# A graph kernel on one core: the steps from a quad's sum to its output rows, moved to other blocks, and a second sum buffer

### Which function is being tuned?

```python
def _L1_gnn_ref(weight, review_feat, attn, cj, ci, prob_w, review_score_w, review_w, src_idx, dst_idx):
    pa = sigmoid(review_feat @ prob_w.T)            # one gate per edge
    ra = sigmoid(review_feat @ review_score_w.T)    # another
    rf = review_feat @ review_w.T                   # 64 x 64 projection
    m = (weight[src_idx] * pa + rf * (ra * attn[:, None])) * cj[src_idx]
    h = segment_sum(m, dst_idx, num_segments=6250)
    return h * ci
...
x = x + _L1_gnn_ref(h, edge_attr_64, edge_weight, node_vec1, node_vec1_n2, ..., src, dst)
```

### Which lines change?

The steps are put at other blocks. `m` is the number of the block in its quad, 0 to 3; the table gives for the sum of quad q the block in whose code the step stands.

| Step | Engine | before | after |
|---|---|---|---|
| `copy_window` | ACT | q+1, m=2 | q+1, m=3 |
| `turn_window` | PE | q+1, m=2 | q+1, m=3 |
| `copy_turned` | ACT | q+1, m=3 | q+2, m=2 |
| `project_window` | PE | q+1, m=3 | q+2, m=2 |
| `finish_rows` | DVE | q+2, m=1 | q+3, m=1 |
| `match_carry` (for quad q+1) | DVE | q+1, m=2 | q+1, m=3 |

The sum has two buffers in SBUF, used in turn, so its copy waits for the projection of two quads earlier. The loads and stores of a quad's rows follow one quad later.

```diff
         src_all = parts_flat[1][:, src_at:src_at + NB * T].bitcast(I32)
         rows_sb = [work[:, k * B:(k + 1) * B] for k in range(8)]
         hot_four = [equal[j][:, :, :].bitcast(F32) for j in range(2)] + [dst_rows_sb[j][:, :, :].bitcast(F32) for j in range(2)]
-        window_sum = sb("window_sum", [WIN, W1])
+        window_sums = [sb("window_sum", [WIN, W1])[:, :], parts_flat[0][0:WIN, 4 * WT + WIN:4 * WT + WIN + W1]]
         out_at = ZW + NB * T
-        assert 2 * CH * W0 <= out_at and ZW + NB * T + T * W0 + 2 * P <= src_at
+        assert 4 * WT + WIN + W1 <= feat_at and 2 * CH * W0 <= out_at and ZW + NB * T + T * W0 + 2 * P <= src_at
         x_windows, out_rows = [[parts_flat[1][:, out_at + (2 * a + j) * D:out_at + (2 * a + j + 1) * D] for j in range(2)]
                                for a in range(2)]
         sum_T = parts_flat[1][0:D, out_at + 4 * D:out_at + 4 * D + WIN]
...
                 if quad >= 1 and quad + 3 < NQ:
                     sp.wait_ge(terms1_step, 16 * quad)
                     load_feat(quad + 3)
-                if quad >= 2:
-                    send_rows(quad - 2)
-                load_x_window(quad)
+                if quad >= 3:
+                    send_rows(quad - 3)
+                if quad >= 1:
+                    load_x_window(quad - 1)
+            send_rows(NQ - 3)
+            load_x_window(NQ - 1)
             send_rows(NQ - 2)
             send_rows(NQ - 1)
             sp.wait_ge(out_set, 16)
...
                 wait(act, terms1_step, 4 * b)
                 nc.scalar.activation(gates_ps.rearrange("p a t -> p (a t)"),
                                      dots[:, :, :].rearrange("p a t -> p (a t)"), ACT.Sigmoid).then_inc(gates_ready, 1)
-                if m == 2 and not first_four(b):
+                if m == 2 and quad >= 2:
+                    copy_turned(quad - 2)
+                if m == last_m(quad) and quad >= 1:
                     copy_window(quad - 1, 1 - odd)
-                if m == last_m(quad) and not first_four(b):
-                    copy_turned(quad - 1)
 
             def copy_constants():
 
...
             def copy_window(quad, odd):
 
                 act.wait_ge(summed1_done, 4 * quad + last_m(quad) + 1)
-                wait(act, window_projected, quad)
-                nc.scalar.activation(window_sum[:, :], ps_beta[odd][0:WIN, 0:W1], ACT.Copy).then_inc(window_copied, 1)
+                wait(act, window_projected, quad - 1)
+                nc.scalar.activation(window_sums[odd], ps_beta[odd][0:WIN, 0:W1], ACT.Copy).then_inc(window_copied, 1)
 
             def copy_turned(quad):
 
...
 
             copy_constants()
             every_block(edges1_windows)
+            copy_turned(NQ - 2)
             copy_window(NQ - 1, (NQ - 1) % 2)
             copy_turned(NQ - 1)
 
...
 
             def edges1_windows(b, quad, half, m, odd):
                 edge_gates(b, quad, m)
-                if m == 1 and not (isinstance(quad, int) and quad < 2):
-                    finish_rows(quad - 2, half - 1, odd)
-                if m == 2 and not first_four(b):
+                if m == 1 and quad >= 3:
+                    finish_rows(quad - 3, (quad - 3) // 2, 1 - odd)
+                if m == last_m(quad) and quad >= 1:
                     match_carry(quad)
                 if not first_four(b):
                     dve.wait_ge(summed1_done, b - 3)
...
                                         feat_gate_ps.unsqueeze(2).broadcast_to([P, T, D]), ALU.mult).then_inc(terms1_step, 1)
 
             every_block(edges1_windows)
+            finish_rows(NQ - 3, (NQ - 3) // 2, (NQ - 3) % 2)
             finish_rows(NQ - 2, (NQ - 2) // 2, (NQ - 2) % 2)
             finish_rows(NQ - 1, (NQ - 1) // 2, (NQ - 1) % 2)
 
...
                 if carries:
                     pe.wait_ge(window_copied, quad)
                     pe.wait_ge(carry_ready, quad)
-                    last = nc.tensor.matmul(ps_beta[odd][0:WIN, 0:W1], carry_hot, window_sum[:, :], start=False, stop=True)
+                    last = nc.tensor.matmul(ps_beta[odd][0:WIN, 0:W1], carry_hot, window_sums[1 - odd], start=False, stop=True)
                 last.then_inc(summed1_done, 1)
-                if m == 2 and not first_four(b):
+                if m == 2 and quad >= 2:
+                    project_window(quad - 2)
+                if m == last_m(quad) and quad >= 1:
                     turn_window(quad - 1)
-                if m == last_m(quad) and not first_four(b):
-                    project_window(quad - 1)
 
             def turn_window(quad):
 
                 pe.wait_ge(window_copied, quad + 1)
                 wait(pe, sum_T_ready, quad)
                 settle(pe)
-                nc.tensor.transpose(sum_turned, window_sum[:, D:W1], ident[:, :]).then_inc(window_turned, 1)
+                nc.tensor.transpose(sum_turned, window_sums[quad % 2][:, D:W1], ident[:, :]).then_inc(window_turned, 1)
 
             def project_window(quad):
 
                 pe.wait_ge(sum_T_ready, quad + 1)
                 wait(pe, out_ready, quad)
                 nc.tensor.matmul(sum_projected, sum_T, review_w_sb[:, :], start=True, stop=False)
-                nc.tensor.matmul(sum_projected, ident[:, :], window_sum[:, 0:D], start=False,
+                nc.tensor.matmul(sum_projected, ident[:, :], window_sums[quad % 2][:, 0:D], start=False,
                                  stop=True).then_inc(window_projected, 1)
 
 
             every_block(edges1_windows)
+            project_window(NQ - 2)
             turn_window(NQ - 1)
             project_window(NQ - 1)
 
```

### What does the profiler show before the change?

One profiled execution on the slowest core, in us unless ns is written; L12 is line 12 of the kernel. 1 busy time (PEld: TensorE's weight loads), 2 busy tenths in 40 slices (PEclk: granted clock), 3 DMA queues, 4 the chain that ended last, 5 costly groups with the idle time before them and its releaser, 6 DMA issues.

```text
span 6113.7 us, 113774 instructions
## 1 busy us (share of the span) xinstructions
PE 4388.5 (72%) x27879; PEld 2797.2 (46%) x27879; DVE 4648.0 (76%) x10241; ACT 2567.3 (42%) x6354; POOL 3564.1 (58%) x3639
## 2 busy tenths in 40 slices
PE   5799999999999999999999923444444444444444
PEld 4555555555555555555555513333333333333333
DVE  3488888888888888888888856667676667667675
ACT  3577677677776777766766730000000000000000
POOL 0255655655655655555655536666666666666665
PEclk9999999999999999999999965555555555555555
DMA  8533333333333333333333331112222211122121
GB/s 217 189 76 76 78 75 77 78 74 78 77 75 77 76 76 77 75 77 75 78 74 78 77 117 44 46 45 50 45 49 46 45 45 46 45 46 49 45 45 34
DMA packets 324280, 435.67 MB, mean 71 GB/s; under 512 B 132852, under 2 KB 204756, under 8 KB 323068
## 3 DMA queue, kind: packets, MB, share of 16 engines
q0 software_dynamic: 122512, 173.81, 14.2%
q1 hardware_dynamic: 188284, 250.00, 13.8%
q10 hardware_dynamic: 13296, 9.92, 0.9%
HBM read 362.45 MB, written 70.96 MB: 71 GB/s over the span
## 4 chain that ended last, share of the span: by engine, by line
DVE 38%; PE 26%; issue 17%; another core or an unknown queue 12%; ACT 4%; DVEq 1%; DMA 1%; ACTq 0%; POOL 0%; SPq 0%; POOLq 0%
PE ps_beta L1932 8%; DVE work L1333 7%; PE ps_hidden L1885 4%; DVE dots L1761 4%; PE ps_hidden L1886 3%; PE ps_sum L1951 3%; DVE work L1755 3%; DVE table_sb L1640 3%; DVE centered L1640 3%; PE ps_beta L1940 3%; DVE work L1794 2%; DVE work L1800 2%; DVE equal L1787 2%; DVE dst_rows_sb L1787 2%
## 5 line engine op out<-in xcount | busy, mean ns | idle before, releaser
L786 POOL DMA_INDIRECT ends<-split_table,parts x1612 | 1584.2, 983 | 1532.8 <-issue 1398.8
L1885 PE MATMUL ps_hidden<-ends_parts,w_high 128*128 128x512 f32 x2418 | 1093.7, 452 | 112.3 <-issue 31.7
L839 POOL DMA_INDIRECT work<-src_table,parts x808 | 797.3, 987 | 602.4 <-DVE work L1800 301.4
L1333 DVE TENSOR_TENSOR work<-work,ps_hidden 128x512 f32<-128x512 f32 x1612 | 1102.8, 684 | 26.1 <-ACT work L923 9.9
L923 ACT ACTIVATE work<-ps_hidden 128x512 f32<-128x512 f32 x1612 | 950.8, 600 | 161.4 <-PE ps_hidden L1886 110.9
L839 POOL DMA_INDIRECT ends<-src_table,parts x804 | 812.3, 1010 | 331.2 <-issue 239.4
L1886 PE MATMUL ps_hidden<-ends_hot,window 128*128 128x512 f32 x2418 | 955.8, 395 | 10.5 <-issue 10.5
L2138 PE MATMUL ps_beta<-work,equal 128*128 128x128 f32 x1616 | 411.9, 435 | 727.0 <-DVE work L1800 580.1
L1338 DVE TENSOR_TENSOR beta<-beta_scaled,ps_beta 128x512 f32<-128x512 f32 x806 | 552.4, 685 | 400.4 <-ACT beta_scaled L981 342.7
L1126 ACT ACTIVATE ps_alpha<-dots 128x8 f32<-128x8 f32 x403 | 72.1, 179 | 1844.0 <-DVE dots L1761 1166.2
L1932 PE MATMUL ps_beta<-work,msg_w_sb 128*64 128x512 f32 x3224 | 830.4, 614 | 14.8 <-DVE work L1333 1.6
(11 more groups left out here) (220 smaller groups left out, 6636.6 us busy)
## 6 DMA issues: line engine op xcount, KB each, us to landing
window<-window_table SPq DMA_DIRECT2D x403, 192.5 KB
parts<-in_edge_attr SPq DMA_DIRECT2D x101, 512.0 KB
dst_rows_sb<-in_dst_rows SPq DMA_DIRECT2D x403, 128.0 KB
ends<-split_table,parts POOLq DMA_INDIRECT x1612
window_table<-parts SPq DMA_DIRECT2D x49, 386.0 KB
sums<-key_rows POOLq DMA_DIRECT2D x403, 32.6 KB
work<-src_table,parts POOLq DMA_INDIRECT x808
ends<-src_table,parts POOLq DMA_INDIRECT x804
```

Of the source, the lines that this page charges most:

```text
L786: pool.indirect_dma_start(out=ends[m][:, t, :], out_offset=None, in_=split_table, in_offset=bass.IndirectOffsetOnAxis(ap=src_all[:, b * T ...
L839: pool.indirect_dma_start(out=ends1_windows[m][:, t, :], out_offset=None, in_=src_table, in_offset=bass.IndirectOffsetOnAxis(ap=src_all[:, ...
L1333: nc.vector.tensor_tensor(hidden[k][:, :], scaled[k % NL][:, :], ps_hidden[k % NL][:, :], ALU.max).then_inc(hidden_ready, 1)
L1885: nc.tensor.matmul(o, w1_high[:, k * P:(k + 1) * P], ends_parts[j][:, :], start=True, stop=False)
```

### How long did it take before?

| What | Value |
|---|---|
| time, median of 3 runs | 6118.27 us (6117.42 to 6123.87) |
| profiled execution, time | 6116.15 us |
| profiled execution, span | 6113.7 us |
| busy: PE / DVE / ACT / POOL | 72% / 76% / 42% / 58% of the span |
| chain that ended last | DVE 38%, PE 26%, issue 17%, another core or an unknown queue 12% |
| 5000 to 5500 us (second layer): busy PE / DVE / ACT / POOL | 215.40 / 340.75 / 23.25 / 327.70 us of 500 |
| granted TensorE clock there | 0.53 |

### What was predicted before the run?

In the second layer no engine was full; long waits at TensorE hand-overs filled a quad's 24.9 us. Savings of 306 and 164 us, scaled to 572, capped at 495 by GpSimd, counted as about 270, gave 5850 us, between 5640 and 6125.

### What happened to the run time?

The edit saved 0.67% of the run time.

The changed kernel takes 6071.42 us (median of 10 runs, 6057.82 to 6078.94), the kernel before 6111.93 us beside it (10 runs, 6095.54 to 6123.87). The ratio is 0.9933, 95% interval 0.9921 to 0.9945: about 40 us faster, where 268 us had been forecast.

A forecast was written before the change was run, and what follows sets the result against it.

The forecast's parts named there:

- The waits at the two steps would shrink: Second layer, ScalarE's copy of the transposed sum and VectorE's finish: added distance takes 306 and 164 us off their waits.
- Only part of it would come back: Second layer: delay partly reappears at the next hand-over; half of 495 us or a little more, about 270, is saved.
- The delays keep their length: Hand-overs from TensorE to copy and finish: delays of 10 to 14 us stay as long when blocks are put between.
- GpSimd bounds a quad at 20 us: GpSimd, second layer: 16 gathers of about 1 us plus 0.25 us issue bound a quad; at most 495 us can go.
- The other side, about 6150 us: Second layer: all hand-overs stall, moved steps meet it elsewhere, finish waits as long as before; about 6150 us, slower 0.15.

### Why was the prediction wrong?

**The main cause.** The change moved the waits of the second layer and hardly ended them. What stops VectorE there is not the distance between the steps of a quad's rows: semaphore updates, TensorE's above all and VectorE's own for shorter times, arrive late while GpSimd issues its gathers without a break. With all gathers kept and only a pause set before each block, none of 321 recorded TensorE updates came over 5 us after the modelled end of its matmul, against 228 of 576 in the changed kernel, and VectorE had no wait left without a named releaser; the pauses themselves made that kernel slower, 6657.4 us. With the rows' steps left out altogether, the kernel still took 6012.8 us, a ratio of 0.986 to the kernel before; the change alone gave 0.993.

**The waits at the two steps would shrink: right; what that is worth was put too high.** The prediction took 470 us off the two waits from 4100 us on, scaled that to 572 us for all quads, and cut it to 495 us by GpSimd's bound. In that stretch the two waits did fall by 420 us, 312.5 at the copy and 107.7 at the finish. But the copy's wait is ScalarE's, and not all of it reached VectorE: from 3650 us on it had cost VectorE 140.0 us, where the sigmoid stood behind the copy on ScalarE, and the finish had cost it 386.9 us. Of these 526.9 us, 325 us went.

**Only part of it would come back: the step that failed.** The prediction named the mechanism, that a delay may last until GpSimd has run out of gathers and reappear at the next hand-over, and then counted on half of the bound or a little more staying saved, 270 us. In fact 255 of the 325 us came back on the same engine: 90 us before the product that makes the features' gate, which waits for VectorE's own last result, 53 us before the comparison of destinations, 52 us before the moves of a sort that runs beside, 25 us before the carry to the next quad, 35 us at three other kinds of line. The listed waits fell by 70 us, the measured time by 40 us. That the time lies within the range given, 5640 to 6125 us, is owed to the range's width.

**The delays keep their length: wrong.** The sum treated 10 to 14 us as a property of the hand-over, which two more blocks would cover. They have no fixed length. In the changed kernel VectorE stood 19.85 us before a sorting move, until 3.8 us after GpSimd's last gather. With GpSimd's lead cut from four buffers to two, the longest wait of the finish fell from 18.5 to 9.4 us, though no step had moved. A reading that fits, but that no run shows by itself: the distance lets VectorE work on a little, so GpSimd keeps getting free buffers and the stretch of late updates goes on.

**GpSimd bounds a quad at 20 us: near, but no run came down to it.** The rows give about 21 us: 16 gathers of 1.0 us, 0.30 us apart. The fastest kernel with all gathers, where GpSimd also waits for TensorE's sums, took 23.1 us a quad from the first gather to the last. With half the gathers left out the kernel took 5327 us, VectorE was busy 491.75 of 500 us, and no update was late.

**The other side, about 6150 us: its mechanism came, its time did not.** The prediction's rival was a stall of all hand-overs, which the moved steps meet again elsewhere. That is nearly what the runs show, with VectorE's waits for its own results besides. But the finish did not wait as long as before in all (386.9 us before, 195.2 us after), only in its longest case (15.3 us, then 18.5 us), and the kernel became 40 us faster and not slower.

**What stays open.** The runs don't show which part of the chip holds the updates back, whether the issuing of the gathers or their transfers. They don't show how much of TensorE's lateness is the report and how much the work itself, since the ends of matmuls are modelled; VectorE's updates, up to 6.3 us late, are less open to that doubt. They don't fully part the break in the gathers from their slower pace: with the pause GpSimd issued 259 to 271 gathers in 500 us, against 329 to 334. Where GpSimd waited for TensorE's sums as well it issued 346, and fewer updates were late (147 of 554), which speaks for the break. TensorE's own stream counts for something too: with half its sum matmuls left out the kernel took 5994.7 us, a ratio of 0.983, with 115 of 421 updates late, and the cause given above doesn't account for that.

### What carries over to other kernels?

A wait whose releaser the trace doesn't name is not yet the property of the step that waits: see what another engine does when such waits end, and leave the step out once, before distance is added. When such waits end each time that one engine runs dry, more slack may only feed that engine and move the stall to the next hand-over. And a wait taken from one engine counts only as far as it reached the engine that sets the pace. Here one added wait on the engine that ran ahead gave 1.2% on top of the change (5947 us, 0.982 of the kernel before), where six moved steps had given 0.7%.

### What was not expected of the hardware?

The update of a finished instruction can be recorded 10 us and more after its end, while its engine works on. In the kernel before, the transpose that ended at 5003.0 us had its update recorded at 5016.9 us, together with the update of a sum that had ended before it, and TensorE had started a whole block's matmuls in between:

```profile
5002.61 0.42 PE L2155 MATMUL ps_hidden<-ident,window_sum 128*64 128x128 f32 x1
...
5008.95 2.07 PE L2138 MATMUL ps_beta<-work,dst_rows_sb 128*128 128x128 f32 x8 [5.91 <-issue]
```

The Trainium skill says in "Perfetto Trace Analysis", section "Per-instruction lifecycle: what the profiler-reported window actually captures", that the propagation of a semaphore falls outside the window that the profile reports on every engine. This trace agrees in so far as these 13.9 us stand in no instruction's time; how much of them is propagation no run here shows.

VectorE's updates normally came 0.01 us after the instruction's end, and in the changed kernel up to 6.3 us after it. So an engine can wait for its own last result for microseconds.

While updates are late an engine can also issue slowly: in the changed kernel two matmuls of one burst started at 5003.68 and 5005.10 us, 1.42 us apart, where matmuls of a burst otherwise follow each other at 0.21 us. In the second layer two such starts within a burst lay over 1 us apart 40 times after the change and 4 times before it, and never with the pause or with half the gathers.

In the second layer this went with unbroken gathers, and pauses of 2.3 us in every block were enough to end it. In the first layer, where GpSimd gathers too, none of 3742 recorded TensorE updates came over 5 us late.
